# Splitting the first loads of a four-layer audio network at sixteen partitions

### Which function is being tuned?

```python
def _tdnn_forward(x, W, b, gamma, beta):          # x (4, 750, 23), W (128, 115)
    B, T, D = x.shape
    L = T - (CONTEXT - 1) * DILATION              # 746
    frames = jnp.stack([jax.lax.dynamic_slice_in_dim(x, k * DILATION, L, axis=1) for k in range(CONTEXT)], axis=2)
    patches = frames.reshape(B, L, CONTEXT * D)
    y = jnp.einsum('blf,of->blo', patches, W) + b
    y = jax.nn.relu(y)
    mean = jnp.mean(y, axis=(0, 1))
    var = jnp.var(y, axis=(0, 1))
    y = (y - mean) * jax.lax.rsqrt(var + BN_EPS) * gamma + beta
    return y
...
```

### What does the change do?

Each patch load of 23 partitions becomes one of 16 partitions and one of 7. The token weight of 115 rows becomes one load of 112 rows and one of 3. The pieces of 16 and 112 rows stay at the head of SyncE's list; those of 7 and 3 rows, and the token vectors, are issued by ScalarE before its first wait. The semaphores count the loads of both lists.

```diff
+        def tap(k, d0, d1):
+            return (patches[k * D_IN + d0:k * D_IN + d1, :, :],
+                    a["x"].rearrange("b d t -> d b t")[d0:d1, :, k:k + T])
+
+        W_SPLIT = CTX * D_IN // 16 * 16
+        early_list = group("patch", [tap(k, 16, D_IN) for k in range(CTX)]) \
+            + group("tok", [(W["tokW"][W_SPLIT:, :], a["tokW"][W_SPLIT:, :]), (W["tokv"][:, :], a["tokv"])])
         load_list = (
-            group("patch", [(patches[k * D_IN:(k + 1) * D_IN, :, :],
-                             a["x"].rearrange("b d t -> d b t")[:, :, k:k + T]) for k in range(CTX)])
-            + group("tok", [(W[k][:, :], a[k]) for k in ("tokW", "tokv")])
+            group("patch", [tap(k, 0, 16) for k in range(CTX)])
+            + group("tok", [(W["tokW"][0:W_SPLIT, :], a["tokW"][0:W_SPLIT, :])])
             + group("attn0", [(W[k][:], a[k]) for k in ("wq", "wk", "wv", "wo", "bo")])
...
-        n_loads = {k: 16 * sum(g == k for g, _, _ in load_list) for k in loaded}
+        n_loads = {k: 16 * sum(g == k for g, _, _ in early_list + load_list) for k in loaded}
...
+            for g, dst, src in early_list:
+                act.dma_start(dst, src).then_inc(loaded[g], 16)
             act.wait_ge(loaded["tok"], n_loads["tok"])
```

### Where does the old version spend its time?

How to read it: one execution, slowest core, us unless ns; L and a number is a source line. 1 busy time by engine, 2 the same in 40 slices (tenths; PEclk the granted TensorE clock), 3 DMA queues, 4 the chain that set the end, 5 groups by cost and what they waited for, 6 DMA issues and landing times. The chain is left out here.

```text
span 2350.5 us, 43245 instructions
## 1 busy us (share of the span) xinstructions
PE 1977.5 (84%) x16022; PEld 1486.0 (63%) x16022; DVE 1273.2 (54%) x3314; ACT 976.4 (42%) x2563; POOL 426.0 (18%) x423
## 2 busy tenths in 40 slices
PE   0699999989989986789995879947957678999997
PEld 0377657757756765767784756636955444569864
DVE  0456556646556655367776357865435433228733
ACT  0355455545545542456663223413632221038700
POOL 2000000000000002432111510003645100014352
PEclk9899989989998997989897969968977789999998
DMA  1300000000000001200101240011221300002211
GB/s 45 130 2 2 1 8 2 2 1 9 2 1 8 2 29 40 54 14 8 35 8 53 57 124 8 8 41 37 71 49 32 112 14 1 5 15 59 57 48 27
DMA packets 83831, 71.68 MB, mean 30 GB/s; under 512 B 13339, under 2 KB 71774, under 8 KB 83244
## 3 DMA queue, kind: packets, MB, share of 16 engines
q1 hardware_dynamic: 73707, 48.58, 6.9%
q0 software_dynamic: 9920, 20.34, 3.8%
HBM read 50.57 MB, written 18.31 MB: 29 GB/s over the span
## 5 line engine op out<-in xcount | busy, mean ns | idle before, releaser
L416 PE MATMUL wide<-shared 128*128 128x128 f32 (+2 forms) x2720 | 629.5, 382 | 25.8 <-ACT shared L1198 18.7
L416 PE MATMUL accs<-shared 128*128 128x64 bf16 (+5 forms) x8522 | 488.2, 212 | 56.0 <-DVE shared L1812 31.1
L416 PEld LDWEIGHTS accs<-shared 128*128 128x128 f16 (+3 forms) x8522 | 459.0, 121 | 70.3 <-DVE shared L1798 22.2
L416 PEld LDWEIGHTS wide<-shared 128*128 128x128 f32 (+1 forms) x2720 | 402.4, 199 | 116.8 <-ACT shared L1198 25.3
L1198 ACT ACTIVATE shared<-wide,nm 128x746 f32<-128x746 f32 (+1 forms) x432 | 290.1, 683 | 64.3 <-DVE nm L1661 28.6
L1270 ACT ACTIVATE shared<-turn 128x384 f16<-128x384 f32 x384 | 169.4, 489 | 305.4 <-PE turn L474 303.4
L1661 DVE TENSOR_REDUCE nm<-wide 128x1 f32<-128x746 f32 x192 | 178.7, 933 | 205.1 <-PE wide L416 205.1
L1114 POOL DMA_INDIRECT shared<-xs,idx x172 | 188.8, 1098 | 488.9 <-issue 190.9
L1138 POOL TENSOR_TENSOR rstd<-ve,nhalf 128x6 f32<-128x6 f32 x35 | 46.8, 1338 | 1261.4 <-DVE ve L1554 1206.8
L474 PEld LDWEIGHTS turn<-ident,shared 128*128 128x128 f32 x1404 | 164.3, 151 | 150.4 <-issue 122.8
L474 PE MATMUL turn<-ident,shared 128*128 128x128 f32 x1404 | 226.3, 300 | 20.6 <-DVE shared L1629 6.6
(11 more groups left out here) (271 smaller groups left out, 2341.1 us busy)
## 6 DMA issues: line engine op xcount, KB each, us to landing
ys<-shared SPq DMA_DIRECT2D x172, 64.0 KB, 1.6
shared<-in_L2w SPq DMA_DIRECT2D x32, 256.0 KB, 5.6
xs<-xn SPq DMA_DIRECT2D x14, 384.0 KB, 2.8
shared<-in_L3w SPq DMA_DIRECT2D x20, 256.0 KB, 5.7
shared<-in_L0w SPq DMA_DIRECT2D x16, 256.0 KB, 4.3
shared<-in_L1w SPq DMA_DIRECT2D x16, 256.0 KB, 4.5
shared<-xs,idx POOLq DMA_INDIRECT x172
w_sh<-in_sh SPq DMA_DIRECT2D x1, 2304.0 KB
```

The source lines that it names most:

```text
L416: return pe.matmul(o, l, r, start=start, stop=stop)
```

### What were the times without the change?

| | |
|---|---|
| time, median of 3 runs | 2355.57 us (2353.69 to 2355.79) |
| span of the profiled execution | 2350.5 us |
| TensorE matmul busy | 1977.5 us (84%) |
| VectorE busy | 1273.2 us (54%) |
| ScalarE busy | 976.4 us (42%) |
| GpSimd busy | 426.0 us (18%) |
| SyncE's DMA queue | 48.58 MB, 6.9% of 16 engines' span |

### What was expected?

Only the first loads were taken to bind until the first matmul at 60.1 us; 6 us transfer, 3 us issue and landing and 2 us for weights put it at about 11 us: 2355.6 - 49 = 2306.5 us, range 2299 to 2320.

### Faster or slower?

Faster: a run takes 1.6% less time than it did.

The changed kernel takes 2316.74 us, the median of 4 runs (2314.86 to 2321.66), against 2354.63 us before: a ratio of 0.984 with a 95% interval of 0.983 to 0.986, 37.9 us less. (The kernel before had four runs by then, one more than in its table above.) The first matmul is at 19.9 us where the earlier trace rows had 60.1 us.

The account below looks back on a forecast made before the run.

Parts of the forecast that it names:

- The cause it named: Before the first matmul: 23-row patch loads run on one engine of sixteen at 25 GB/s, so it waits until 60.1 us.
- little else binds: Around the first matmul: GpSimd's constants end at 16.3 us; attention weights are first read 28 us after it and move forward.
- pieces of 7 rows leave the single engine: Early loads: 418 KB in 7-row pieces expected over several engines; on one engine they would need 16.7 us.
- the second queue: Early loads: 418 KB of 7-row pieces go out on a second queue; no separate gain was given for it.
- the transfer: Early loads: all 1.43 MB need 4.8 us at 300 GB/s; 6 us expected with 7-row pieces over several engines.
- 3 us of issue and landing: Before the first matmul: 3 us for issuing and landing the early loads, part of the about 11 us.
- 2 us lost to the weights behind: Before the first matmul: 2 us lost to the weights that now follow the early loads at once.
- The prediction's way to the other side: Bulk weights share the 7-row pieces' one engine and shifted stages meet lower clocks: near 2362 us; slower given 0.02.

### Why was the prediction right on the cause and 11 us too large in the gain?

Right: it forecast 2306.5 us, with a range of 2299 to 2320, for a kernel that now takes 2316.7 us, 37.9 us less than before. The cause it named is the one that acts: each load of 23 partitions ran on one of 16 DMA engines at 25 GB/s (a DMA share of 0.06), and the first matmul waited 60.1 us for 1.43 MB, nearly all of it such loads. Cut at 16 partitions, they keep all engines busy, and the first matmul comes at 19.9 us. The patch loads alone carry that: with only them split the first matmul was at 19.5 us and the time 2314.6 us; with only the weight split it was at 60.0 us and the time 2355.3 us.

Right: that little else binds. The first attention matmul stands 28.0 us behind the first matmul, 28.1 us before, so the weights that it needs, now loaded at the same time, hold nothing up.

Right too: that pieces of 7 rows leave the single engine. Loaded by themselves they kept 0.47 to 0.51 of the engines busy.

Idle in the end: the second queue. With two queues and nothing split the first matmul was at 60.3 us; with everything split on one queue it was at 18.6 us.

Mis-sized: the transfer. The prediction had 3 us of issue and landing, 6 us of transfer and 2 us lost to the weights behind, a first matmul at 11 us and 49 us gained; it came 8.9 us later. That the time lies in the range all the same is the range's width and not the sum. Two terms were too small:

- The 6 us rested on the 300 GB/s that the bulk weights to 128 partitions had (4.8 us for 1.43 MB), with a little more for the pieces of 7 rows. To 16 neighbouring partitions the same engines bring less: loaded by themselves, three pieces of 16 rows moved at about 130 GB/s over the whole transfer and at 101 to 107 GB/s in its middle, the same rows to every eighth partition at about 236 GB/s. In the kernel itself, with nothing else in flight, the pieces of 16 and 7 rows moved at 76 to 79 GB/s from 4 to 8 us. Putting the patch rows at every fifth partition, with the later weights held, brought the first matmul from 16.2 to 10.1 us; without the hold, from 19.9 us (19.2 us in a second profile) to 12.6 us. That is 6.1 to 7.3 us for the destination.
- The weights behind were priced at 2 us and cost 3.7 us: holding them until the early loads had landed moved the first matmul from 19.9 to 16.2 us. With the rows at every fifth partition the hold was worth 2.5 us, from 12.6 to 10.1 us.

With both taken away, the first matmul is at 10.1 us. The prediction's sum without its 2 us for the weights was 9 us, so that about 1 us is left for everything else in it.

The last 2.3 us of the missing gain, 40.2 us at the first matmul against 37.9 us in the time, are scatter of the executions, as far as the runs show, and no cost of the change. In the profiled execution the stages were as long as before until 837 us; then one stretch of the same work took 162.9 us instead of 158.6 us. The same stretch in the kernel before, in the changed kernel, and in a second profile of the changed kernel (busy us of PE, PEld, DVE, ACT, POOL, then granted clock, DMA share, GB/s):

```profile
877.05:1035.67 158.62, 112.54 (x778) 96.27 (x779) 72.78 (x252) 60.11 (x186) 57.69 (x55) 0.80 0.18 46
```

```profile
836.58:999.47 162.89, 116.31 (x778) 98.82 (x779) 72.70 (x252) 59.96 (x186) 57.65 (x55) 0.78 0.17 45
```

```profile
838.11:996.89 158.78, 112.55 (x778) 96.22 (x779) 72.69 (x252) 60.09 (x186) 57.82 (x55) 0.80 0.18 46
```

The same 778 matmuls were busy 3.8 us longer at a mean granted clock of 0.78 instead of 0.80, and the second profile has neither the loss nor the lower clock there (it lost 3 us in an earlier stage instead, 152.1 us for 149.0 us). In the series of that second profile the changed kernel took 2313.5 us, 42.3 us less than the kernel before beside it. Why one execution is granted less is not shown.

The prediction's way to the other side, 2362 us by weights that share the engines and by lower clocks, did not come about: the weights took 3.7 us, and the lower clock about 4 us of one execution.

### What carries over to other kernels?

A DMA share near 1.0 says that the engines have work, not that bytes flow (72 GB/s at a share of 1.13 here): read the GB/s beside it, and if it is low, look at how many partitions, and which, the loads write. A load of 23 rows sat on one engine; cutting it at 16 put all sixteen to work (first matmul from 60.1 to 19.9 us), and spreading its rows over the partitions raised the rate (to 12.6 us). The spreading changes only the order of the weight's rows where the order of a contraction is free, though the issues took longer here. Loads that nobody needs yet took 2.5 to 3.7 us from those that gate the first matmul, and holding them costs one wait; in the time that gain did not stand clear of the scatter.

### What did the runs show of the hardware that was not expected?

- The same 16 rows went at 101 to 107 GB/s to neighbouring partitions, after 182 GB/s at first, and at 197 to 301 GB/s to every eighth one, with the engines about equally busy (1.00 to 1.06 and 0.96 to 0.97 in the middle).
- Ten loads to every fifth partition kept SyncE 7.45 us, ten to neighbouring ones 4.03 us, though they were of the same sizes and the data moved faster (first matmul at 12.0 against 18.6 us). Why, was not tried.
- Two queues writing different patches at once reached 134 GB/s at first, against 76 GB/s with pieces of 16 rows on one queue and of 7 rows on the other, and then 40 GB/s at a share of 0.94 for 2 us, so that nothing was gained (first matmul at 16.6 against 16.2 us). The same pieces on one queue, 16 rows first, had 121 GB/s from 4 to 6 us.
- A first matmul that is 2.5 us earlier, 10.1 against 12.6 us, does not show in the time: the medians were 2311.3 and 2306.6 us in two series of the earlier one, 2306.3 us in the later one. The stages behind scatter by more: one stage took 149.1 and 146.2 us in the two profiles of the earlier one, and one stretch 162.9 and 158.8 us in two profiles of the changed kernel.
